# Suffix sums of V in an attention kernel: narrow TensorE products made full 128x128 ones

**Trace summary.** One profiled execution on the slowest core, in us unless ns is written; L12 is line 12 of the kernel. 1 busy time (PEld: TensorE's weight loads), 2 busy tenths in 40 slices (PEclk: granted clock), 3 DMA queues, 4 the chain that ended last, 5 costly groups with the idle time before them and its releaser, 6 DMA issues.

```text
span 2317.1 us, 39467 instructions; the slowest of 8 cores (2308.1 to 2317.1 us)
## 1 busy us (share of the span) xinstructions
PE 2217.4 (96%) x14744; PEld 1192.9 (51%) x14744; DVE 1042.4 (45%) x1501; ACT 1312.5 (57%) x1524; POOL 154.5 (7%) x296
## 2 busy tenths in 40 slices
PE   4899999999999989799999999999999999999996
PEld 3576667666776644444444444444444444444443
DVE  4545554554545435744444444544443222232335
ACT  3544443444444433576667766677766665666684
POOL 0000000000000000000000000000000000000020
PEclk9999999999999999999999999999999999999998
DMA  9779888878889683888888788787885454656587
GB/s 236 194 182 264 237 220 237 238 228 234 239 232 243 165 173 91 237 228 246 245 232 248 228 244 243 240 243 226 244 245 157 137 146 140 168 139 165 151 229 253
DMA packets 105147, 489.24 MB, mean 211 GB/s; under 512 B 11720, under 2 KB 11736, under 8 KB 79360
## 3 DMA queue, kind: packets, MB, share of 16 engines
q1 hardware_dynamic: 63360, 331.38, 49.1%
q0 software_dynamic: 41600, 155.34, 26.7%
HBM read 503.45 MB, written 16.78 MB: 225 GB/s over the span
## 4 chain that ended last, share of the span: by engine, by line
PE 88%; DVE 4%; DMA 3%; ACT 2%; issue 2%; DVEq 0%; ACTq 0%; SPq 0%; POOL 0%; POOLq 0%
PE R L1333 38%; PE R L1343 17%; PE R L1124 13%; PE R L1137 10%; PE R L1214 3%; PE R L1249 3%; PE R L1201 3%; DVE stats L572 1%; DMA fs<-DownR 1%; DMA wv<-WvR 1%; PE R L1149 1%; DVE bst L809 1%; DMA fs<-UpL 1%; PE R L1221 0%; DVE x L803 0%
## 5 line engine op out<-in xcount | busy, mean ns | idle before, releaser
L1333 PE MATMUL R<-h_T,tt 128*128 128x512 bf16 x4032 | 870.7, 379 | 1.4 <-DVE tt L765 1.4
L1333 PEld LDWEIGHTS R<-h_T,tt 128*128 128x128 bf16 x4032 | 394.3, 98 | 476.7 <-issue 1.6
L993 ACT ACTIVATE strip<-R 128x512 bf16<-128x512 f32 (+3 forms) x384 | 183.0, 489 | 390.6 <-DVE R L671 272.9
L1137 PE MATMUL R<-wv,arena_a 128*128 128x128 bf16 x4096 | 262.6, 222 | 29.6 <-ACT arena_a L939 14.4
L1137 PEld LDWEIGHTS R<-wv,arena_a 128*128 128x128 bf16 x4096 | 247.2, 100 | 42.6 <-issue 32.4
L1124 PE MATMUL R<-arena_a,wk 128*128 128x512 bf16 x1024 | 248.7, 381 | 3.8 <-DVE Kb L609 2.4
L1012 ACT ACTIVATE tt<-fs,s_up 128x1024 bf16<-128x1024 f32 x126 | 143.7, 1140 | 136.3 <-PE R L1333 136.3
L765 DVE TENSOR_TENSOR tt<-tt,G_b 128x1024 bf16<-128x1024 bf16 x126 | 87.2, 692 | 182.5 <-ACT G_b L1015 182.5
L1012 ACT ACTIVATE tt<-fs,s_gate 128x1024 bf16<-128x1024 f32 x126 | 142.8, 1133 | 15.2 <-DMA fs<-GateL 14.7
L1124 PEld LDWEIGHTS R<-arena_a,wk 128*128 128x128 bf16 x1024 | 97.8, 98 | 101.1 <-issue 7.9
L765 DVE TENSOR_TENSOR tt<-tt,strip 128x1024 bf16<-128x1024 bf16 x126 | 87.2, 692 | 138.9 <-ACT strip L1015 138.8
(11 more groups left out here) (205 smaller groups left out, 2489.5 us busy)
## 6 DMA issues: line engine op xcount, KB each, us to landing
arena_x<-DownR SPq DMA_DIRECT2D x64, 1024.0 KB, 9.9
fs<-UpL SPq DMA_DIRECT2D x126, 512.0 KB, 6.0
fs<-GateL POOLq DMA_DIRECT2D x126, 512.0 KB, 8.1
arena_x<-UpL SPq DMA_DIRECT2D x32, 1024.0 KB, 7.6
arena_x<-GateL SPq DMA_DIRECT2D x32, 1024.0 KB, 8.5
abx<-UpL SPq DMA_DIRECT2D x32, 1024.0 KB, 8.1
abx<-GateL SPq DMA_DIRECT2D x32, 1024.0 KB, 8.7
fs<-DownR SPq DMA_DIRECT2D x64, 512.0 KB, 5.1
```

What stands on the lines that cost most here:

```text
L993: s.activation(pst[e % 4][:, 0:nt * 128], bank[e % 3][:, 0:nt * 128], AF.Exp).then_inc(sx, 1)
L1137: ins = t.matmul(bank_of(n)[:, (c % 4) * 128:(c % 4 + 1) * 128], h_Tv[:, dc, c * 128:(c + 1) * 128], wv[h % 2][:, dc * 128:(dc + 1) * 128] ...
L1333: ins = t.matmul(reg[:, t0:t1], w_t[:, dc * 128:(dc + 1) * 128], h2_Tv[:, dc, t0:t1], start=(dc == 0 and t0 % 512 == 0), stop=(dc == DC - ...
```

**Timings so far.**

- time, median of 3 runs: 2316.23 us (2314.02 to 2316.39)
- profiled execution, span of its slowest core: 2317.1 us
- spans of its eight cores: 2308.1 to 2317.1 us
- granted TensorE clock, by core: 0.988 to 0.993
- TensorE products, busy: 2217.4 us, 96% of the span
- ScalarE, VectorE, GpSimd, busy: 1312.5, 1042.4, 154.5 us
- share of TensorE in the chain that ended last: 88%

**Computes.**

```python
q, k, v = ((x @ W).reshape(B, T, H, Dh) for W in (Wq, Wk, Wv))   # B 4, T 2048, H 16, Dh 128
scores = jnp.einsum('bthd,bshd->bhts', q, k)
mask = jnp.tril(jnp.ones((T, T), dtype=scores.dtype))
scores = scores * mask                       # masked scores are 0, not -inf
attn = jax.nn.softmax(scores / T ** 0.5, axis=-1)
out = jnp.einsum('bhts,bshd->bthd', attn, v).reshape(B, T, H * Dh)
return out @ Wo
...
x = x + _layernorm(_L0_attn_ref(_layernorm(x), Wq, Wk, Wv, Wo))
x = x + _layernorm(_L0_ffn_ref(_layernorm(x), W_up, W_gate, W_down))   # D 2048, D_EXPERT 8192
```

**Modification.** U becomes a strip of 8 columns of zeros and 128 of ones; for key tile k the weights are the 128 columns that start at 7 - k, so that columns k + 1 and beyond are ones. The products fill all 128 rows of their PSUM bank, of which rows 0 to 7 are as before, and all 128 are copied to vsufT. G gets 120 rows of zeros, so rows 8 to 127 of vsufT add nothing. Each product with G is 128 rows deep. U in HBM grows from 128x64 to 128x136, G from 8x1024 to 128x1024.

```diff
-    G = np.zeros((QT, TQ), np.float32)
+    G = np.zeros((128, TQ), np.float32)
     for k in range(QT):
         G[k, k * 128:(k + 1) * 128] = 1.0
-    U = np.zeros((128, QT, QT), np.float32)
-    for k in range(QT):
-        U[:, k, k + 1:] = 1.0
+    U = np.zeros((128, QT + 128), np.float32)
+    U[:, QT:] = 1.0
...
-    vsufT = [at(tdn1_h, f"vsufT{i}", (QT, vw), BF16, delta=288 * i) for i in range(3)]
+    vsufT = [at(tdn1_h, f"vsufT{i}", (128, vw), BF16, delta=288 * i) for i in range(3)]
...
-    G_b = G_b_h.ap()[0:QT, :]
+    G_b = G_b_h.ap()
...
-                v.tensor_copy(vsufT[h % 3][:, :], bank_of(n)[0:QT, 0:vw]).then_inc(ev, 1)
+                v.tensor_copy(vsufT[h % 3][:, :], bank_of(n)[:, 0:vw]).then_inc(ev, 1)
...
                 for c in range(TT):
-                    ins = t.matmul(bank_of(n)[0:QT, 0:vw], U_b[:, (c % QT) * QT:(c % QT + 1) * QT],
+                    k = c % QT
+                    ins = t.matmul(bank_of(n)[:, 0:vw], U_b[:, QT - 1 - k:QT - 1 - k + 128],
                                    Vb[h % 3][:, c * vw:(c + 1) * vw],
...
                     for k in tiles:
-                        ins = t.matmul(ps_pv(k), G_b[0:QT, k * 128:(k + 1) * 128],
-                                       vsufT[h % 3][0:QT, :],
+                        ins = t.matmul(ps_pv(k), G_b[:, k * 128:(k + 1) * 128],
+                                       vsufT[h % 3][:, :],
                                        start=False, stop=True, skip_group_check=True)
```

More of the change, by code:

```diff
@@ L55, in core_consts @@
     masks[1] = float(par.owned[1 - parity][0] < par.owned[parity][0])
-    G = np.zeros((QT, TQ), np.float32)
+    G = np.zeros((128, TQ), np.float32)
     for k in range(QT):
         G[k, k * 128:(k + 1) * 128] = 1.0
-    U = np.zeros((128, QT, QT), np.float32)
-    for k in range(QT):
-        U[:, k, k + 1:] = 1.0
+    U = np.zeros((128, QT + 128), np.float32)
+    U[:, QT:] = 1.0
     return dict(masks=np.ascontiguousarray(masks.transpose(1, 0, 2)).reshape(128, 256).astype(BF),
-                Gmat=G.astype(BF), Umat=U.reshape(128, QT * QT).astype(BF),
+                Gmat=G.astype(BF), Umat=U.astype(BF),
                 identb=np.eye(128, dtype=np.float32).astype(BF))
@@ L112, in build_program @@
     masks_in = nc.dram_tensor("masks", [128, 256], BF16, kind="ExternalInput").ap()
-    G_in = nc.dram_tensor("Gmat", [QT, TQ], BF16, kind="ExternalInput").ap()
-    U_in = nc.dram_tensor("Umat", [128, QT * QT], BF16, kind="ExternalInput").ap()
+    G_in = nc.dram_tensor("Gmat", [128, TQ], BF16, kind="ExternalInput").ap()
+    U_in = nc.dram_tensor("Umat", [128, QT + 128], BF16, kind="ExternalInput").ap()
     identb_in = nc.dram_tensor("identb", [128, 128], BF16, kind="ExternalInput").ap()
@@ L183, in build_program @@
     scr = at(tdn1_h, "scr", (128, 2 * EC), F32)
-    vsufT = [at(tdn1_h, f"vsufT{i}", (QT, vw), BF16, delta=288 * i) for i in range(3)]
+    vsufT = [at(tdn1_h, f"vsufT{i}", (128, vw), BF16, delta=288 * i) for i in range(3)]
     masks_b = at(tdn1_h, "masks_b", (128, 256), BF16, delta=1088)
-    U_b = at(tdn1_h, "U_b", (128, QT * QT), BF16, delta=1600)
+    U_b = at(tdn1_h, "U_b", (128, QT + 128), BF16, delta=1600)
     tdn2 = sb("tdn2", (128, TQ), BF16)
```

**Effect.** Change in run time: -0.4%.

| | before | after |
|---|---|---|
| time, median of 6 runs each | 2316.31 us | 2307.45 us |
| ratio, 95% interval | | 0.996 (0.9948 to 0.9972) |
| profiled execution, span of the slowest core | 2317.1 us | 2307.2 us |
| spans of the eight cores | 2308.1 to 2317.1 us | 2297.2 to 2307.2 us |
| first product with U, mean of the cores | 142.6 us | 142.4 us |

A forecast was written before the change was run, and what follows sets the result against it. The prediction took TensorE to bound the kernel between about 143 and 830 us. Savings of 9.4, 2.2 and 0.5 us made 12.1; allowing for transfers and waits, it took 11.5 off 2316.2, giving 2304.7 us, range 2301 to 2312.

The forecast's parts named there:

- TensorE bounds the attention loop, so a saving there reaches the end: Between about 143 and 830 us TensorE is busy almost without a break; time saved there should reach the end nearly whole.
- The borders around the products that add the sums: 9.4 us: Products with G: steps in (150 ns) and out (160) fall to 57; 3 groups x 16 heads x 0.196 us.
- the sum: All predicted savings on TensorE together: 9.4 us, 2.2 us and 0.5 us, making 12.1 us.
- The borders around the products that form the sums: 2.2 us: Products with U: 80 ns late on the way in, way out taken as equal; 14 suffixes inside the loop x 0.16 us.
- The products themselves become faster, 59 to 57 ns, 0.5 us: Steps between the 16 products with U shrink from 59 to 57 ns: 16 x 15 x 2 ns = 0.5 us.
- Larger transfers of the two constant matrices, up to 1 us: Larger G and U transfers during the first stage cost up to 1 us against the saving.
- What turns into waits: A little of the TensorE saving turns into waits for ScalarE; no separate size given.
- The feared slower weight loads: Full U weights at odd 2-byte offsets: some 80 ns more for each of 256 loads, 20 us, ending at 2325; slower 0.06.

**Why the prediction was right, and which of its steps missed.**

**Main cause.** A product whose weights have at most 64 rows or at most 64 columns next to a full one starts some 95 ns late, the full one after it 90 to 101 ns late, and the one after that another 10 ns. The change took these borders away. With the products that add the sums made full alone the kernel took 2308.67 us, ratio 0.9965, nearly the 2307.45 us (0.996) of the whole change. With as many narrow products but 7 passages a head through them in place of 3 it took 2328.6 us, ratio 1.0054. With the rows of the products that add the sums set from 8 to 128, one value a head, the delay into them was 95 or 96 ns up to 64 rows and 0 from 65 on.

**TensorE bounds the attention loop, so a saving there reaches the end.** Right in the main: steps worth 11.8 us a core shortened the loop by 10.5 us on the mean core (9.4 on core 7); what comes ahead of the loop and behind it stayed (142.6 to 142.4 us, and 1487.2 to 1487.6 us).

**The borders around the products that add the sums: 9.4 us.** Right in mechanism and nearly in size: the steps went from 153 to 57 ns on the way in and from 147 to 57 on the way out, 8.9 us by the steps of core 7. The prediction had the way out 13 ns too long, 160 in place of 147, as it took 57 ns for the step inside the group, which is 67. Two things that the sum didn't have gave 0.5 us more (the steps inside the groups, 67 to 57 ns) and 0.4 (the step behind the way out). That 9.4 comes so near to the 9.3 us of borders and following steps is luck: the misread 13 ns stand where the following 10 ns belong. It was forecast from a single group in the timeline, and all 384 entries on the eight cores had it. The Trainium skill, TensorEngine Tiling (Array Packing), Key Properties, says that a change of tiling mode drains TensorE. The Trainium skill, TensorEngine Tiling (Array Packing), Available Configurations, lists settings of 32, 64 and 128 rows and columns. The traces agree in this: the jump between 64 and 65 rows lies where by that list the array goes over to its full setting. A whole drain they don't show: the first narrow product starts at 222.19 us, while the record of the last full one, whose end is modelled, runs from 222.04 to 222.26. By the Trainium skill, TensorE: Matmul & The Clock Gate, Part 3, The mechanism, a weight load is pulled ahead of running products when it goes to rows of the array that don't conflict or to the background weight buffer; the traces have loads ahead between full products (the load at 220.65, its product at 220.70) and not across a border (both at 222.19 us).

**The borders around the products that form the sums: 2.2 us.** The way in was right in kind and read 13 ns too short, 80 ns from the rounded starts where it was 93. The way out was taken as equal and as a gain in all 14 heads of the loop. In 9 of 14 it was (155 to 60 ns), one waits some 760 ns in both kernels, and in four the next projection product waits for a PSUM bank that VectorE is still copying (CAST from 223.26 to 223.95 us, product at 224.10), and arriving earlier there gave a longer step, 219 to 224 ns in place of 155. By its borders this part was worth 1.8 us and not 2.2, and the steps behind the ways out (226 to 215 ns) gave 0.15 more; alone it gave a ratio of 0.9989 (0.9975 to 1.0004) and a loop 2.3 us shorter.

**The products themselves become faster, 59 to 57 ns, 0.5 us.** This step missed, it was worth nothing: the 16 products that form the sums step by 59 ns after as before, and at each width from 8 to 128 columns. The 57 was read from four other products and carried over. What holds these sixteen at 59 wasn't looked for. In the total it is made up by the 0.5 us from inside the groups that add the sums, which is luck.

**Larger transfers of the two constant matrices, up to 1 us.** Not seen: the first product that forms the sums started at 142.6 us before and 142.4 after on the mean core, which varies by 5 us from core to core.

**What turns into waits.** The prediction took this for a little and put it on ScalarE. It was the largest miss: the steps into the value products of the loop grew by 1.2 to 1.8 us a core, 1.4 on the mean. At least 0.5 of the 1.2 us of core 7 is VectorE's: the first value product of a head waits until VectorE has read the sums of the head before, which takes 1.59 to 1.60 us from the last product that adds them, before and after. In the 5 of 15 changes of head on core 7 that stood at this floor already, the saved way out gave nothing. What the others wait for wasn't taken apart. So of 12.1 us by the sum 11.8 were there in the steps and 10.5 were left in the loop of the mean core, where the forecast took off only 0.6 for transfers and waits together. Between that and the 8.9 us of the slowest core lies the spread from run to run (interval 6.5 to 12.0).

**The feared slower weight loads.** They didn't come: loads of full weights that start at each of eight neighbouring 2-byte offsets took 96 to 102 ns, where those of 8 columns had taken 82 to 89, and the step stayed at 59.

**What to carry to other kernels.**

Look at both borders of a small product, not at its length: in a dense stream of full bf16 products each visit to one of at most 64 rows or columns cost some 196 ns on top here (96 in, 90 out, 10 on the step behind). Pad such a product with zeros to more than 64, best to 128 (products of 65 to 127 rows still stepped by 61 ns inside their group in place of 57), or put the narrow ones together in one group so that the borders are few. Count the gain only where the next product isn't about to wait for another engine: there the time saved comes back as a wait.

**What the runs showed of the hardware that was not expected.**

- The threshold is sharp: 64 rows cost 95 or 96 ns in and 92 out, 65 rows 0 and -1. Between 8 and 64 nothing changes, so 32 to 33 is no border against full products.
- The way out has a tail: the step behind the first full product is 10 ns longer too (67 in place of 57 ns for two products of 129 columns, 226 in place of 216 for 512).
- Inside a group the step depends on the rows in three levels: 67 ns up to 64, 61 from 65 to 127, 57 at 128.
- Out of a single narrow product to a full one it was 158 ns, out of a group of two or three 147.
- 16 products in a row over V with 129 moving columns step by 59 ns at every width of their weights, where full products of 129 columns elsewhere in the loop step by 57.
